# Reordering the head by matmul operand, the last strip's convolution one product earlier with its rows stored in parts, and the loads with four token blocks first

### Which function is being tuned?

```python
xn = layernorm(x)                                   # x: 2048 tokens x 1024, fp32
W  = (nibble - zero) * scale                        # int4, groups of 64, for gate, up, down
h  = silu(xn @ Wg.T) * (xn @ Wu.T)                  # 2048 x 2752
out = x + s4(xn) + h @ Wd.T
# s4(xn): irfft(rfft(xn, 2L) * rfft(K, 2L))[:L] + D * xn, a causal convolution
# of length L = 1024 whose kernel K comes from a 64-state model
```

### Which lines change?

The 56 pairs are taken in a new order (`BLOCKS`), operand by operand, with 15 transposed before the first product, and the rest placed before products of units 0, 1 and 2. The lists of GpSimd, ScalarE and VectorE follow that order, with the statistics of blocks 4 to 7 behind the first weight tile's work. GpSimd's sums share one buffer, and the buffers of blocks 4 to 7 lie elsewhere. The loads bring blocks 0 to 3, then both slabs of tile 0, then blocks 4 to 7. In the last strip each convolution piece stands one product earlier, and its rows are stored in three parts per pair of rows. The steps of the s4 kernel's computation in units 29 to 35 come one unit later.

```diff
-X_ORDER = (A11, A12, A22, S1, S3, S2, S4)
-X_POS = {j: i for i, j in enumerate(X_ORDER)}
-HEAD_BANK = [("v0", "v1", "x1", "y1", "z1", "x0", "y0", "z0")[(n + 1) % 8] for n in range(28)] + \
-            ["v0", "v1", "x1", "y1", "z1"] * 2 + ["v0", "v1"] * 2 + \
-            ["v0", "v1", "y0", "z0", "x0"] * 2 + ["v0", "v1"] * 2
+
+BLOCKS = [(0, A11), (1, A11), (0, S2), (1, S3), (0, S1), (0, A12), (2, A11), (0, S3), (1, S1), (1, A12), (3, A11),
+          (1, S2), (2, A12), (3, A12), (2, S1), (2, S3), (3, S1), (2, S2), (0, S4), (1, S4), (0, A22), (3, S3), (3, S2),
+          (1, A22), (2, S4), (2, A22), (3, S4), (3, A22), (4, S1), (4, A11), (5, A11), (5, A12), (6, A11), (7, A11),
+          (5, S1), (6, S1), (7, S1), (4, S3), (4, S2), (5, S3), (4, A12), (5, S2), (6, A12), (6, S3), (6, S2), (7, S3),
+          (7, S2), (7, A12), (4, S4), (5, S4), (4, A22), (5, A22), (6, S4), (7, S4), (6, A22), (7, A22)]
+BLOCK = {b: n for n, b in enumerate(BLOCKS)}
+HEAD_BANK = ["v0", "v1", "x1", "y1", "z1"] * 6 + ["v0", "v1"] * 2 + ["v0", "v1", "y0", "z0", "x0"] * 2 + \
+            ["v0", "v1", "y0"] + ["v0", "v1"] * 2 + ["v0", "y1", "z1", "x1", "v1"]
+
+
+def transposed(q):
+
+    return max(BLOCK[q, j] for j in range(7)) + 1
...
-BESIDE = [(28, 30), (30, 33), (33, 34), (34, 35), (35, 36), (36, 37), (37, 40),
-          (40, 41), (41, 42), (42, 43), (43, 44), (44, 45), (45, 46), (46, 56)]
-
-
-STATS = (0, 1, 2, 3, 5, 4, 6, 7)
-RSTD = (0, 1, 2, 3, 4, 5, 7, 6)
-NORM = (0, 1, 2, 3, 4, 5, 7, 6)
-SUMS = [(0, S1), (0, S3), (0, S2), (0, S4), (1, S1), (1, S3), (2, S1), (2, S3), (1, S2), (2, S2), (1, S4),
-        (2, S4), (3, S1), (3, S3), (4, S1), (3, S2), (4, S3), (3, S4), (5, S1), (5, S3), (4, S2), (5, S2),
-        (4, S4), (5, S4), (6, S1), (6, S3), (6, S2), (6, S4), (7, S1), (7, S3), (7, S2), (7, S4)]
+BESIDE = [15, 23, 24, 24, 24, 30, 30, 30, 30, 30, 32, 32, 33, 34, 49, 50, 53, 56, 56, 56, 56, 56]
+
+
+STATS = (0, 1, 2, 3, 4, 5, 6, 7)
+RSTD = (0, 1, 2, 3, 4, 5, 6, 7)
+NORM = (0, 1, 2, 3, 4, 5, 6, 7)
+SUMS = [(0, S1), (0, S3), (0, S2), (1, S1), (1, S3), (1, S2), (2, S1), (0, S4), (2, S3), (3, S1), (2, S2), (1, S4),
+        (3, S3), (3, S2), (2, S4), (3, S4), (4, S1), (4, S3), (4, S2), (5, S1), (5, S3), (6, S1), (6, S3), (6, S2),
+        (7, S1), (5, S2), (7, S3), (7, S2), (4, S4), (5, S4), (6, S4), (7, S4)]
...
+    if sp_ == 3:
+        return [35 + i] if 1 <= i <= 12 else []
...
         x_first = [at(f"xa{q}", [P, 2, H], f32, X0 + (56 + 8 * q) * K1) for q in range(4)]
-        sum_first = [at(f"xs{q}", [P, 3, SB], f32, X0 + (88 + 6 * q) * K1) for q in range(4)]
-        x_second = [at(f"xb{q}", [P, 2, H], f32, (H0 + 12 * K1, H0 + 28 * K1, H0 + 20 * K1, W0 + 8 * K1)[q]) for q in range(4)]
-        sum_second = [[at(f"xt{i}", [P, SB], f32, H0 + (36 + 2 * i) * K1) for i in range(3)],
-                      [at(f"xu{i}", [P, SB], f32, (H0, W0 + 28 * K1, W0 + 30 * K1)[i]) for i in range(3)]]
+        x_second = [at(f"xb{q}", [P, 2, H], f32, (X0 + 104 * K1, H0 + 34 * K1, H0 + 20 * K1, W0 + 8 * K1)[q])
+                    for q in range(4)]
+
+        sums = at("sums", [P, 2, 4, SB], f32, X0 + 88 * K1)
...
             load_x(0)
             load_x(1)
+            load_x(2)
+            load_x(3)
             load_gate(0)
-            load_x(2)
             load_up(0)
-            for q in range(3, 8):
-                load_x(q)
+            load_x(4)
+            load_x(5)
+            load_x(6)
+            load_x(7)
             load_gate(1)
...
-            store_out(3, 0)
-            store_out(3, 1)
+
+            for h, cols, last in ((0, slice(0, H), 5), (1, slice(SB, H), 4), (1, slice(0, SB), 6)):
+                for s in range(2):
+                    sp.wait_ge(acc_done, 14 * 3 + 2 * last + s + 1)
+                    sp.wait_ge(conv_added, 12 * 3 + 6 * s + 3 * h + 3)
+                    tile = 8 + 2 + s
+                    sp.dma_start(out_d[(tile + 4 * h) * P:(tile + 4 * h + 1) * P, cols], acc[s][:, h, cols])\
+                        .then_inc(out_done[s], 16)
             for s in range(2):
-                sp.wait_ge(out_done[s], 128)
+                sp.wait_ge(out_done[s], 144)
...
+            x_sum_of(1, S1)
             x_rstd(2)
+            x_sum_of(1, S3)
+            x_sum_of(1, S2)
+            x_sum_of(2, S1)
+            w_low(0, B11)
+            x_rstd(3)
+            w_low(0, B21)
             x_sum_of(0, S4)
-            x_sum_of(1, S1)
-            x_sum_of(1, S3)
-            x_sum_of(2, S1)
-            x_rstd(3)
             x_sum_of(2, S3)
-            x_sum_of(1, S2)
+            x_sum_of(3, S1)
             x_sum_of(2, S2)
             x_sum_of(1, S4)
+            w_low(0, B22)
+            x_sum_of(3, S3)
+            x_sum_of(3, S2)
             x_sum_of(2, S4)
-            x_rstd(4)
-            x_sum_of(3, S1)
-            x_rstd(5)
-            x_sum_of(3, S3)
-            x_sum_of(4, S1)
-            x_sum_of(3, S2)
-            x_sum_of(4, S3)
             x_sum_of(3, S4)
-            x_sum_of(5, S1)
-            x_rstd(7)
-            x_sum_of(5, S3)
-            x_sum_of(4, S2)
-            x_sum_of(5, S2)
-            x_sum_of(4, S4)
-            x_sum_of(5, S4)
-            x_rstd(6)
-            w_low(0, B11)
-            w_low(0, B21)
-            w_low(0, B22)
             w_low(0, T1)
             w_low(0, T3)
             w_low(0, T2)
             w_low(0, T4)
...
             def products(n, t, p, j):
-                if n == 0:
-                    pe.wait_ge(xlo_done, max(22 + X_POS[j], head_banks_free(("x0", "y0", "z0"), 28)))
+                if n in (0, 2):
+                    pe.wait_ge(xlo_done, max(BLOCK[q, j] for q in range(4 * p, 4 * p + 4)) + 1)
                 if n == 1 and j == 0:
-                    pe.wait_ge(xlo_done, head_banks_free(("x1", "y1", "z1"), 42))
-                if n == 2:
-                    pe.wait_ge(xlo_done, max(50 + X_POS[j], head_banks_free(("x0", "y0", "z0"), 56)))
+                    pe.wait_ge(xlo_done, head_banks_free(("x1", "y1", "z1"), 34))
+                if n == 2 and j == 0:
+                    pe.wait_ge(xlo_done, head_banks_free(("x0", "y0", "z0"), 50))
+                if n == 3 and j == 0:
+                    pe.wait_ge(xlo_done, head_banks_free(("x1", "y1", "z1"), 56))
...
-            for b in range(28):
-                x_transposes(b)
-            for n in range(2):
+            blocks = 0
+            for n in range(3):
                 for i, j in enumerate(TURN):
-                    products(n, n, 0, j)
-                    for b in range(*BESIDE[7 * n + i]):
+                    for b in range(blocks, BESIDE[7 * n + i]):
                         x_transposes(b)
-            for n in range(2, 41):
+                    blocks = BESIDE[7 * n + i]
+                    products(n, n % 2, n // 2, j)
+            for n in range(3, 41):
...
             x_stats(0)
             x_stats(1)
             x_stats(2)
             gate(0)
-            x_low(0)
+            for b in range(0, 3):
+                x_low(b)
             x_stats(3)
-            x_low(1)
-            x_stats(5)
-            x_low(2)
-            x_stats(4)
-            x_low(3)
-            x_stats(6)
-            x_low(4)
+            for b in range(3, 9):
+                x_low(b)
             up(0)
-            x_low(5)
-            x_stats(7)
-            for b in range(6, 23):
+            for b in range(9, 15):
                 x_low(b)
             t_sum(0, T1)
+            t_sum(0, T3)
+            for b in range(15, 18):
+                x_low(b)
+            t_sum(0, T2)
+            t_sum(0, T4)
+            for b in range(18, 23):
+                x_low(b)
+            x_stats(4)
             x_low(23)
-            t_sum(0, T3)
-            x_low(24)
-            t_sum(0, T2)
-            x_low(25)
-            t_sum(0, T4)
-            for b in range(26, 32):
+            gate(1)
+            up(1)
+            for b in range(24, 30):
                 x_low(b)
-            gate(1)
+            t_sum(1, T1)
+            t_sum(1, T3)
...
+            x_stats(5)
+            t_sum(1, T2)
+            c12(0)
+            x_stats(6)
+            h_first(0, 0, 0)
+            h_second(0, 0, 0)
+            x_stats(7)
+            x_low(30)
+            t_sum(1, T4)
+            x_low(31)
+            h_s3(0, 0)
             x_low(32)
-            up(1)
-            x_low(33)
-            t_sum(1, T1)
-            x_low(34)
-            t_sum(1, T3)
-            c12(0)
-            t_sum(1, T2)
-            h_first(0, 0, 0)
-            x_low(35)
-            t_sum(1, T4)
-            for b in range(36, 40):
-                x_low(b)
-            h_second(0, 0, 0)
-            for b in range(40, 45):
-                x_low(b)
             c12(1)
             h_first(1, 1, 0)
-            x_low(45)
+            for b in range(33, 47):
+                x_low(b)
             h_second(1, 1, 0)
-            for b in range(46, 56):
```

(205 more changed lines are left out.)

4 lines of the change are left out of this document (2 added, 2 removed).

### What did one profiled run look like?

One profiled execution on the slowest core, in us unless ns is written; L12 is line 12 of the kernel. 1 busy time (PEld: TensorE's weight loads), 2 busy tenths in 40 slices (PEclk: granted clock), 3 DMA queues, 4 the chain that ended last, 5 costly groups with the idle time before them and its releaser, 6 DMA issues.

```text
span 1376.2 us, 16940 instructions
## 1 busy us (share of the span) xinstructions
PE 1313.8 (95%) x6302; PEld 625.4 (45%) x6302; DVE 917.0 (67%) x1008; ACT 461.8 (34%) x815; POOL 665.4 (48%) x484
## 2 busy tenths in 40 slices
PE   3688999999999999999999999899999999999998
PEld 2454444444444444444444444344444444444444
DVE  7965798989989889997797977434434423241432
ACT  5744444555455454544454544310000000000000
POOL 6862776878878787875686877520000000000000
PEclk8799999999999999999999999999999999999999
DMA  9111554454646454544455455999373344336331
GB/s 315 34 47 39 156 159 153 141 181 146 187 131 187 138 179 126 171 152 123 151 153 163 127 157 161 366 395 324 102 235 123 100 156 166 115 100 222 100 100 61
DMA packets 165168, 218.08 MB, mean 158 GB/s; under 512 B 42205, under 2 KB 122719, under 8 KB 163167
## 3 DMA queue, kind: packets, MB, share of 16 engines
q1 hardware_dynamic: 163646, 200.69, 46.7%
q10 hardware_dynamic: 1440, 16.32, 2.9%
HBM read 139.64 MB, written 77.34 MB: 158 GB/s over the span
## 4 chain that ended last, share of the span: by engine, by line
PE 76%; DVE 5%; issue 1%; ACT 1%; POOL 1%; DMA 0%; SPq 0%; ACTq 0%; DVEq 0%
PE px L1382 24%; PE px L1469 17%; PE pz L1382 11%; PE pz L1469 8%; PE py L1382 6%; PE pv L1496 6%; PE py L1469 4%; DVE wf L1554 1%; DVE wf L1551 1%; DVE wf L1555 0%; DMA w_d<-ds 0%; POOL ds L703 0%; DVE hf L1682 0%; POOL hs L713 0%; DVE hf L1685 0%
## 5 line engine op out<-in xcount | busy, mean ns | idle before, releaser
L1382 PE MATMUL px<-xo,wo 128*128 128x512 f16 x2016 | 467.1, 385 | 13.3 <-ACT u L1006 9.5
L1382 PEld LDWEIGHTS px<-xo,wo 128*128 128x128 f16 x2016 | 199.4, 99 | 256.7 <-issue 19.4
L694 POOL TENSOR_TENSOR wo<-wf,wo 128x512 f16<-128x512 f32 x147 | 233.7, 1600 | 69.1 <-ACT wo L952 69.1
L713 POOL TENSOR_TENSOR hs<-hf,hs 128x512 f16<-128x512 f32 x154 | 204.3, 1332 | 99.5 <-ACT hs L987 97.2
L1469 PE MATMUL px<-wd,hr 128*128 128x512 f16 x1056 | 232.3, 379 | 0.0
L1382 PE MATMUL pz<-xo,wo 128*128 128x512 f16 x1008 | 231.3, 379 | 0.1
L1469 PEld LDWEIGHTS px<-wd,hr 128*128 128x128 f16 x1056 | 102.2, 98 | 118.8
L1382 PEld LDWEIGHTS pz<-xo,wo 128*128 128x128 f16 x1008 | 98.6, 98 | 118.6 <-issue 0.8
L952 ACT ACTIVATE wo<-wf 128x512 f16<-128x512 f32 x147 | 91.5, 623 | 89.0 <-DVE wf L1555 81.2
L1554 DVE TENSOR_TENSOR wf<-wf,sz 128x1024 f32<-128x1024 int32 x63 | 118.4, 1879 | 2.2
L1469 PE MATMUL pz<-wd,hr 128*128 128x512 f16 x528 | 116.6, 379 | 0.0
(11 more groups left out here) (230 smaller groups left out, 1387.4 us busy)
## 6 DMA issues: line engine op xcount, KB each, us to landing
h_d<-hs SPq DMA_DIRECT2D x154, 256.0 KB, 2.4
hr<-h_d SPq DMA_DIRECT2D x56, 704.0 KB, 4.3
w_d<-ds SPq DMA_DIRECT2D x73, 256.0 KB, 2.0
wd<-w_d ACTq DMA_DIRECT2D x4, 2816.0 KB, 15.5
sz<-in_sz_gate SPq DMA_DIRECT2D x21, 512.0 KB, 5.1
sz<-in_sz_up SPq DMA_DIRECT2D x21, 512.0 KB, 4.8
sz<-in_sz_down SPq DMA_DIRECT2D x20, 512.0 KB, 5.1
xc_d<-xo SPq DMA_DIRECT2D x8, 1024.0 KB, 7.5
```

The source lines that it names most:

```text
L694: pool.tensor_tensor(w_dest(t, j, 1), w_place_of(j), w_dest(t, j, 0), ALU.subtract).then_inc(wlo_done, 1)
L713: pool.tensor_tensor(hs[:, j, :, 1, :], h_place_of(p, j), hs[:, j, :, 0, :], ALU.subtract)\
L1382: done = pe.matmul(bank[:, :], wo[t % 2][:, j, wp, k * P:(k + 1) * P], xo[p][:, j, xp, k, :], start=(j in (0, 3) and k == 0 and wp == 0 an ...
```

### How fast was the old version?

| | value |
|---|---|
| time, median of 3 runs | 1380.62 us (1374.71 to 1381.23) |
| the profiled execution | 1377.99 us, span 1376.2 us |
| mean granted TensorE clock | 0.978 |
| busy: PE / DVE / ACT / POOL | 95% / 67% / 34% / 48% |

### Did it help?

Faster: a run takes 1.5% less time than it did.

The kernel after takes 1356.37 us (median of 4 runs, 1353.14 to 1360.26), the kernel before 1377.66 us in the same comparison; the ratio is 0.9846, 95% interval 0.9804 to 0.9889. The profiled executions have spans of 1354.9 and 1376.2 us, 21.3 us apart.

A forecast was written before the change was run, and what follows sets the result against it. TensorE, busy 95% of the span, was taken to set the time, with VectorE the limit in the head. The sum was 1380.6 - 9 (head) - 2 (end), about 1369.5 us, range 1361 to 1379.

The forecast's parts named there:

- 9 in the head: Stretch before all token blocks are ready: reordering the same work was to gain 8 to 10 us.
- The first product near 40 us, the second near 50: Head: first product needs only 11 low parts and four statistics passes; second waits for the fourth low weight part.
- The sums "keep GpSimd busy until about 108 us", so unit 2 starts 8 us sooner: Head: GpSimd's sums of blocks 5 to 7 set when unit 2 starts, 115.8 us before, some 8 us sooner after.
- The sixth product: Head: it waits for low parts placed behind the dequantization of tile 1, near 69 us.
- Transposes in unit 2 against the wait there: Unit 2: seven blocks of transposes cost about 3.4 us, against 4.06 us that TensorE waited for ScalarE there before.
- From unit 3 on everything moves forward unchanged: Unit 3 onward: the head's gain is carried along, with no further gain or loss until the end.
- The end, 2 us: Behind the final VectorE addition: 4.5 us of storing whole rows; a quarter of the data remains, so about 2 us go.

### Why was the prediction right in its direction and wrong in its size?

The forecast was 1369.5 us (1361 to 1379), a gain of 11 us: 9 in the head (the stretch before all token blocks are ready), nothing between, 2 at the end. Measured were 1356.4 us and a gain of 21.3 us. Two steps failed: the head was worth 13.9 us and not 9, and a part of the change that had been counted as nothing was worth 4.4. (A unit is a group of seven matrix products of the first stage; a pair is a token block with one operand, and has to be transposed before the products that use it; the lead is how much earlier the kernel after reaches the same product than the kernel before.)

**The main cause.** VectorE is full early in the head (19.8 of the 20 us from 20 to 40 us). The new order takes the layernorm statistics of the token blocks of the second half, four passes of about 3 us each, out of the way of what the first products need. With those four passes alone put back in VectorE's list, unit 2, the first group of products on the second half of the tokens, started at 107.7 instead of 100.8 us. The lead over the kernel before fell from 13.9 to 5.3 us and the time rose from 1356.4 to 1368.4 us. The profiled spans are 11.1 us apart. Of these the statistics account for the 7.0 us up to unit 2, a third of the whole gain and the largest part of it that a run shows; two executions with the same code had differed in the head by 2.4 us. Another 1.6 us were lost in unit 3, where the product behind a wait ran in 4.4 instead of 2.8 us at a granted clock of 0.60 instead of 1.00 (all five variants of the kernel after had 0.60 to 0.65 there), and 2.2 us in unexplained gaps at the start of the last stage.

**The first product near 40 us, the second near 50: right, but not what counts.** They came at 39.2 and 50.4 us. With 23 pairs transposed first, the first product started 6.2 us later and unit 2 at the same time; with all 28 first, 11.8 us later and unit 2 0.45 us later. TensorE waited between its early products anyway, and lost next to nothing when they came later and closer together. The deferred statistics had been counted for this first product alone, and not for unit 2, where they paid.

**The sums "keep GpSimd busy until about 108 us", so unit 2 starts 8 us sooner: the step that failed.** Unit 2 started at 100.75 us, 15.05 us sooner. The last sum that it needs was done on GpSimd at 97.6 us, and the last transposes ahead of it waited for VectorE, not for GpSimd:

```profile
96.33 1.27 POOL L710 TENSOR_TENSOR xb<-xb,sums 128x512 f32<-128x512 f32 x1
...
99.59 1.31 PE L1375 MATMUL pv<-ident,xb 128*128 128x128 f32 x8 [1.13 <-DVE xo L1564]
```

The prices ahead of that were too high as well. The sixth product, behind the dequantization of tile 1, was expected near 69 us and started at 65.9; the two slabs were done at 63.0. VectorE's operations with two operands in SBUF, the memory on the chip, took 1.2 us each there while GpSimd waited, and 2.2 us while it summed: four sums put into the gap beside them stretched both slabs from 6.7 to 10.9 us. That agrees with the Trainium skill, SBUF — State Buffer, section "Who interferes with whom", by which a VectorE instruction with two inputs in SBUF contends with a GpSimd instruction that reads SBUF, and the later of the two is held up. How much of the difference between 8 and 15 us this is stays open: with the four sums in, unit 2 started only 0.7 us later, in an execution that had come to the slabs 2.4 us earlier.

**What makes up the 15.05 us.** Up to unit 2, TensorE was idle for 40.5 us before (115.80 less 75.28 busy) and 31.2 us after (100.75 less 69.59); with the statistics put back it was idle 38.1 us (107.74 less 69.61). So 7.0 us are the statistics, 2.4 us other waits, and 5.7 us less busy time. Of this, seven pairs' transposes (about 3.4 us) only moved into unit 2; for the rest, the granted clock up to unit 2 was 0.95 instead of 0.85, but with the statistics early it was 0.90 at the same busy time, so its cause is not settled. The windows that show the busy times (the stretch and its length, then busy us and instructions of TensorE, its weight loads, VectorE, ScalarE and GpSimd, the granted clock, the DMA share, GB/s), of the kernels before, after, and with the statistics early, in this order:

```profile
0.00:115.80 115.80, 75.28 (x395) 50.73 (x395) 89.19 (x144) 65.76 (x103) 73.92 (x73) 0.85 0.36 118
```

```profile
0.00:100.75 100.75, 69.59 (x367) 45.23 (x368) 83.68 (x138) 63.40 (x98) 74.33 (x74) 0.95 0.43 135
```

```profile
0.00:107.74 107.74, 69.61 (x367) 45.44 (x367) 81.19 (x138) 63.45 (x98) 72.06 (x75) 0.90 0.38 126
```

Neither the 2.4 us of other waits nor the shorter busy time was isolated by a run; what is left untested is the operand order, above all of the second half. The loads' order is not among the causes: with the old order the span was 1354.6 against 1354.9 us.

**Transposes in unit 2 against the wait there: right at first, then partly given back.** Unit 2 took 21.7 us (100.75 to 122.41) where it had taken 24.2, with its transposes in place of the 4.06 us wait on ScalarE. A wait of 3.0 us on ScalarE came back in unit 3, and the lead fell from 17.6 us at the start of unit 3 to 15.0 behind that wait and 13.9 by unit 15. There was luck in the 13.9: the product behind the wait ran at full clock in this profile alone, and with the 1.4 to 1.6 us that it cost the five variants the lead would have been about 12.4 us (an estimate).

**"From unit 3 on everything moves forward unchanged": failed.** The diff also took the s4 steps one unit later, and the sum gave that no price. Before, TensorE stood for 3.3 us in unit 29 on a chain of small VectorE operations, and the product behind it ran in 5.18 instead of 2.75 us, at a granted clock of 0.51. The kernel before with only this and the new end took 1371.7 us (ratio 0.9966, interval 0.9936 to 0.9995), its trace 4.4 us further ahead from unit 29 on. That is a fifth of the whole gain.

**The end, 2 us: right.** From TensorE's last matmul to the end of the span took 5.3 us before and 3.2 us after.

The sum as measured: 13.9 + 4.4 + 0.9 (around the change of stages, not explained) + 2.1 = 21.3 us. The sum as predicted was 9 + 0 + 2. Runs and their traces isolate 7.0 us of the 13.9, the 4.4 and the 2.1; the other 6.9 us of the head and the 0.9 stay open.

### What carries over to other kernels?

Where a side engine is full and feeds TensorE, look for work in its list that the next products don't need, and put it behind: four passes of 3 us were worth 7 us here, while starting the first product 12 us earlier was worth half a microsecond. Price an operation by the rows in which its neighbour engine does what it will do in the new order, not by a mean. And go through every hunk of a diff with the list of TensorE's waits: a shift of an index from 29 to 30 met a 3.3 us wait and gave 4.4 us.

### What did the runs show of the hardware?

- VectorE's operations with two inputs in SBUF took 1.22 us beside an idle GpSimd and 2.17 us beside one that summed without a pause, and those GpSimd sums took about 1.8 us instead of 1.28: both engines paid.
- After the same 3.0 us wait of TensorE, the same 12 matmuls took 2.76 us at a granted clock of 1.00 in one execution, and 4.15 to 4.39 us at 0.60 to 0.65 in the executions of five kernels that differ from it elsewhere. A difference of 1.5 us between two profiles can be that alone.
- Two executions whose code is the same up to the dequantization of tile 1 reached it at 56.3 and 53.9 us. A shift of 2 us in the head of one profile says little.
- Two kernels, the one with all 28 pairs first and the one with the early statistics, have gaps of 0.5, 0.5 and 1.2 us without a releaser at the start of the last stage, where neither edit acts; the kernel with 23 pairs first has one of 0.4 us, and the kernels before and after have none. What makes them stays open.
